# A decoder layer on eight cores: earlier bias rows, finer GpSimd pieces, a new order of calls and fewer full matmuls at the head

### What does this kernel compute?

```python
# mixer, per head h, 16 channels, state 64
logA = W_logA x + b_logA ; XBC = silu(W_XBC x + b_XBC) ; X, Bm, Cm = split(XBC)
cum  = cumsum(logA over tokens)
Y    = sum_j [j <= i] exp(cum_i - cum_j) * (Cm_i . Bm_j) * X_j
x = layernorm(x + ((W_gate x + b_gate) * Y) @ W_out.T + b_out)
# cross attention, 16 heads of 16, padded context tokens masked out
q = x @ q_w + q_b ; k, v = split(ctx @ kv_w + kv_b)
x = layernorm(x + softmax(mask(q k^T * 16**-0.5)) v @ proj_w + proj_b)
# feed-forward, 1024 wide
x = layernorm(x + relu(x @ W1 + b1) @ W2 + b2)
```

### What does the change do?

The bias rows are zeroed by GpSimd in two parts, and loaded in two parts by the sync queue, the first ahead of everything else there; the transfer of block 4 moves to ScalarE's queue. GpSimd's low parts of the weights, and its residual bias add, are cut into pieces of half the size or less. VectorE's adds in front of the norms, its gate product, its three attention pieces and the feed-forward's low part become calls of their own. All four call lists and the banks are set anew. The head has 4 full matmuls in place of 12, and the one between the early calls is gone; one in the attention stage stays.

```diff
 # TensorE
-                pe.wait_ge(w1_rest, 2)
+                pe.wait_ge(w1_rest, 4)
...
-                pe.wait_ge(w2_rest, 2)
+                pe.wait_ge(w2_rest, 4)
...
-            fill(0, 12)
+            fill(0, 4)
             tok(4, 0, 2)
             tok(0, 4, 6)
             tok(1, 0, 2)
-            tok(2, 4, 6)
-            bc(0, 0, 0, 2)
-            keys(4)
-            tok(3, 0, 6)
-            fill(5, 1)
-            tok(5, 2, 4)
-            tok(6, 0, 6)
-            values(2)
-            cum(0, 3)
-            gate(0, 4)
-            bc(0, 1, 0, 6)
+            cum(0, 4)
+            tok(2, 0, 6)
+            bc(0, 0, 2, 4)
+            keys(0)
+            tok(3, 6, 2)
+            tok(5, 0, 4)
+            gate(0, 6)
+            values(7)
+            gate(1, 6)
+            tok(6, 0, 2)
+            bc(0, 1, 4, 6)
+            cum(1, 0)
+            cum(2, 1)
             tok(7, 2, 4)
...
 # ScalarE
-            def load_rows():
-                act.wait_ge(br_zero, 1)
-                for r in range(2):
-                    eng.dma_start(braw[r:r + 97:32, :], a["brow"]).then_inc(ld_br, DMA)
+            def load_x(t):
+                eng.dma_start(xt[:, t, :, :], a["xt"][t]).then_inc(ld_x[t], DMA)
...
             start()
-            load_rows()
+            load_x(4)
             silu_table()
...
 # VectorE
                 eng.memset(ones, 1.0).then_inc(one, 1)
-                eng.memset(braw[0:98, :], 0.0).then_inc(br_zero, 1)
...
-            def norm_stats(k, n, bk, resid, r):
+            def norm_add(k, n, bk, resid, r):
+                eng.tensor_tensor(r, bk[:, 0:D], resid, ALU.add).then_inc(ln_add[k], 1)
+
+            def norm_stats(k, n, r):
                 s_ = st[:, k, n, :]
-                eng.tensor_tensor(r, bk[:, 0:D], resid, ALU.add).then_inc(ln_add[k], 1)
...
 # GpSimd
+            def rows_zero():
+                eng.memset(braw[0:98, 0:ROW], 0.0).then_inc(br_zero, 1)
+                eng.memset(braw[0:98, ROW:], 0.0).then_inc(br_zero, 1)
...
             def w1_lo(k):
+                k, c = k // 2, slice(512 * (k % 2), 512 * (k % 2) + 512)
                 pool.wait_ge(w1_top, 1)
-                eng.tensor_tensor(w1l[:, k, :], w1r[:, k, :], w1h[:, k, :].bitcast(F), ALU.subtract).then_inc(w1_rest, 1)
+                eng.tensor_tensor(w1l[:, k, c], w1r[:, k, c], w1h[:, k, c].bitcast(F), ALU.subtract).then_inc(w1_rest, 1)
...
-                k = slice(4 * k, 4 * k + 4)
+                k = slice(2 * k, 2 * k + 2)
...
-            def x_resid():
+            def x_resid(n):
                 pool.wait_ge(ld_b, DMA)
                 pool.wait_ge(ld_xr, DMA)
-                eng.tensor_tensor(xr[:, :, :], xr[:, :, :], bo.unsqueeze(1).to_broadcast([128, NT, D]), ALU.add).then_inc(x_bias, 1)
+                eng.tensor_tensor(xr[:, n, :], xr[:, n, :], bo, ALU.add).then_inc(x_bias, 1)
...
+            x_resid(0)
+            x_resid(1)
+            w1_lo(0)
+            w1_lo(1)
             decayed_pre()
             decay(0, 0)
             decay(0, 1)
+            w1_lo(2)
+            w1_lo(3)
             decay(1, 0)
-            x_resid()
             decay(1, 1)
-            w1_lo(0)
+            decay(2, 0)
+            x_resid(2)
             rstd(0, 0)
...
             rstd(2, 1)
+            x2_bias(3)
             rstd(2, 2)
-            x2_bias(3)
             rstd(2, 3)
 # SyncE
+            def load_rows():
+                sp.wait_ge(br_zero, 1)
+                for r in range(2):
+                    eng.dma_start(braw[r:r + 97:32, 0:ROW], a["brow"][:, 0:ROW]).then_inc(ld_br, DMA)
...
-            load_x(4)
+            load_rows()
             load_x(0)
             load_x(5)
             load_wb()
+            load_rows2()
             load_x(1)
...
             load_w1()
+            rows(0)
             load_resid()
-            rows(0)
             rows(1)
```

More of the change, by code:

```diff
@@ L191, in build @@
         ld_x, ld_wt, ld_wb, ld_wg = [sem(f"ld_x{t}") for t in range(NP + NT)], sem("ld_wt"), sem("ld_wb"), sem("ld_wg")
-        ld_br, br_zero, br_top, br_rest, br2_top, br2_rest = (
-            sem("ld_br"), sem("br_zero"), sem("br_top"), sem("br_rest"), sem("br2_top"), sem("br2_rest"))
+        ld_br, ld_br2, br_zero, br_top, br_rest, br2_top, br2_rest = (
+            sem("ld_br"), sem("ld_br2"), sem("br_zero"), sem("br_top"), sem("br_rest"), sem("br2_top"), sem("br2_rest"))
         ld_w, ld_b, ld_kv, ld_xr, ld_w1, ld_w2 = sem("ld_w"), sem("ld_b"), sem("ld_kv"), sem("ld_xr"), sem("ld_w1"), sem("ld_w2")
@@ L632, in _ @@
[L632 to L639, removed]
-            score(1, 4)
-            mx_turn(2, 0)
+            diff(0, 0, 2)
+            diff(0, 1, 4)
+            bc(1, 0, 0, 6)
+            gmat(0, 0, 2)
+            pre_state(4)
+            ecum(1, 5)
+            cum(3, 0)
+            gmat(0, 1, 2)
+            diff(1, 0, 6)
@@ new lines, in _ @@
+            state_turn(0, 4)
+            diff(1, 1, 0)
+            state_in(0, 5)
+            inter(0, 2)
+            y(0, 3)
+            gmat(1, 0, 4)
+            state_turn(1, 0)
+            gmat(1, 1, 6)
+            diff(2, 0, 0)
+            bc(1, 1, 2, 4)
+            diff(2, 1, 0)
+            inter(1, 6)
+            y(1, 7)
+            out_proj(0, 6)
+            ecum(2, 7)
+            out_proj(1, 2)
+            gmat(2, 0, 3)
+            state_in(1, 2)
+            diff(3, 0, 5)
@@ new lines, in _ @@
+            gmat(2, 1, 0)
+            state_turn(2, 2)
+            x1_turn(0, 5)
+            gmat(3, 0, 6)
+            x1_turn(1, 3)
+            query(0, 2)
+            inter(2, 0)
+            y(2, 1)
+            state_in(2, 0)
+            score_max(0, 2)
+            query(1, 0)
+            out_proj(2, 1)
+            mx_turn(0, 0)
+            diff(3, 1, 2)
+            score_max(1, 4)
+            state_turn(3, 0)
+            ecum(3, 1)
+            gmat(3, 1, 2)
+            score(0, 4)
@@ L642, in _ @@
+            mx_turn(1, 0)
+            x1_turn(2, 1)
+            inter(3, 2)
+            y(3, 3)
+            query(2, 0)
+            score(1, 4)
+            out_proj(3, 0)
+            pv(0, 1)
+            score_max(2, 2)
+            x1_turn(3, 0)
+            pv(1, 6)
+            mx_turn(2, 7)
+            query(3, 0)
+            attn_proj(0, 7)
             score_max(3, 0)
             score(2, 4)
-            attn_proj(0, 0)
+            attn_proj(1, 0)
             mx_turn(3, 1)
-            pv(1, 2)
@@ L666, in _ @@
[L666 to L669, removed]
+            fill(2, 1)
+            score(3, 0)
+            x2_turn(0, 4)
+            pv(2, 5)
+            x2_turn(1, 6)
+            pv(3, 7)
+            attn_proj(2, 5)
+            ffn1(0, 0, 0)
+            attn_proj(3, 2)
+            ffn1(0, 1, 6)
+            x2_turn(2, 2)
+            ffn1(0, 2, 4)
+            x2_turn(3, 3)
+            ffn1(0, 3, 0)
+            ffn1(1, 0, 2)
+            ffn1(1, 1, 6)
@@ L671, in _ @@
+            ffn1(1, 2, 0)
+            ffn2(0, 4)
+            ffn1(1, 3, 2)
+            ffn2(1, 0)
+            ffn2(2, 1)
+            ffn2(3, 0)
         @block.scalar
@@ L801, in _ @@
             tok(1, 0)
+            cum_hi(0)
             tok(1, 1)
@@ L810, in _ @@
             tok(5, 1)
+            w1_hi()
             tok(6, 0)
             tok(6, 1)
-            cum_hi(0)
-            w1_hi()
             bc(0, 1, 0)
+            cum_hi(1)
+            bc(0, 1, 1)
             tok(7, 0)
-            bc(0, 1, 1)
-            cum_hi(1)
+            cum_hi(2)
             tok(7, 1)
@@ L828, in _ @@
             bc(1, 0, 0)
+            bc(1, 0, 1)
             cum_hi(3)
-            bc(1, 0, 1)
             exp_table()
+            ecum(1)
+            state_turn(0)
             exp_diff(1, 0)
-            ecum(2)
-            state_turn(0)
             exp_diff(1, 1)
+            state_turn(1)
+            exp_diff(2, 0)
             silu_table()
             bc(1, 1, 0)
-            state_turn(1)
             bc(1, 1, 1)
             exp_table()
-            exp_diff(2, 0)
             exp_diff(2, 1)
+            ecum(2)
+            exp_diff(3, 0)
+            x1_turn(0)
             state_turn(2)
-            x1_turn(0)
-            exp_diff(3, 0)
             query(0)
-            ecum(3)
+            x1_turn(1)
+            query(1)
+            mx_turn(0)
             exp_diff(3, 1)
             state_turn(3)
-            mx_turn(0)
-            x1_turn(1)
+            ecum(3)
             p_soft(0, 0)
+            mx_turn(1)
+            x1_turn(2)
             p_soft(0, 1)
-            query(1)
-            x1_turn(2)
+            query(2)
+            p_soft(1, 0)
+            p_soft(1, 1)
             p_sum(0)
+            w2_hi()
             x1_turn(3)
-            query(2)
-            mx_turn(1)
+            mx_turn(2)
+            p_sum(1)
             query(3)
-            p_soft(1, 0)
-            mx_turn(2)
-            p_soft(1, 1)
             p_soft(2, 0)
```

(177 more changed lines are left out.)

66 lines of the change are left out of this document (removed).

### What did one profiled run look like?

One profiled execution on the slowest core, in us unless ns is written; L12 is line 12 of the kernel. 1 busy time (PEld: TensorE's weight loads), 2 busy tenths in 40 slices (PEclk: granted clock), 3 DMA queues, 4 the chain that ended last, 5 costly groups with the idle time before them and its releaser, 6 DMA issues.

```text
span 126.8 us, 3551 instructions; the slowest of 8 cores (124.8 to 126.8 us)
## 1 busy us (share of the span) xinstructions
PE 112.0 (88%) x1510; PEld 92.4 (73%) x1510; DVE 74.6 (59%) x172; ACT 68.1 (54%) x117; POOL 44.0 (35%) x61
## 2 busy tenths in 40 slices
PE   6936999998999993999999999699799997999950
PEld 5615969776878881778878879577557997999940
DVE  2013443134424569696798576357779949996581
ACT  0405755599999886536152806646822874970000
POOL 6840000000094598066337010006444395005241
PEclk9995555579999999599999999999999999999998
DMA  3999990005000000000000370000000000000121
GB/s 105 159 271 278 285 353 21 0 0 173 4 6 9 6 5 3 0 0 5 3 5 0 54 282 5 0 5 0 5 0 0 0 5 0 0 3 5 41 82 42
DMA packets 3504, 7.04 MB, mean 56 GB/s; under 512 B 536, under 2 KB 2584, under 8 KB 3232
## 3 DMA queue, kind: packets, MB, share of 16 engines
q1 hardware_dynamic: 3328, 6.58, 17.8%
q10 hardware_dynamic: 160, 0.23, 0.7%
HBM read 6.22 MB, written 0.52 MB: 53 GB/s over the span
## 4 chain that ended last, share of the span: by engine, by line
PE 62%; DVE 17%; ACT 8%; DMA 5%; issue 4%; POOL 2%; ACTq 1%; POOLq 0%; DVEq 0%
PE banks L543 7%; PE banks L374 6%; PE banks L532 6%; DMA b_raw<-in_brow 5%; PE banks L273 5%; PE banks L425 4%; PE banks L327 3%; PE banks L442 3%; PE banks L385 3%; PE banks L512 3%; PE banks L397 2%; DVE bx_main L1027 2%; PE banks L364 2%; DVE y_turned L1000 2%; DVE hidden L1090 2%
## 5 line engine op out<-in xcount | busy, mean ns | idle before, releaser
L1278 POOL TENSOR_TENSOR ln<-ln,w_tok 128x1 f32<-128x1 f32 x12 | 6.9, 574 | 40.0 <-DVE ln L1022 40.0
L532 PE MATMUL banks<-x_turned,w_top 128*128 128x256 f32 x64 | 12.1, 289 | 0.7 <-DVE bx_main L1087 0.7
L719 ACT ACTIVATE decay<-banks 128x1024 f32<-128x1024 f32 x8 | 8.1, 1035 | 7.0 <-PE banks L364 7.0
L751 ACT ACTIVATE bx_prefix<-banks,n_valid 77x1024 f32<-77x1024 f32 x8 | 8.7, 1108 | 5.9 <-PE banks L485 5.9
L543 PE MATMUL banks<-w_top,hidden 128*128 128x256 f32 x64 | 11.8, 283 | 0.0
L1248 POOL TENSOR_TENSOR xd_prefix<-bx_prefix,decay_prefix 128x512 f32<-128x512 f32 x1 | 1.6, 1619 | 27.2 <-ACT decay_prefix L698 27.2
L983 DVE TENSOR_TENSOR decay<-banks,decay 128x1024 f32<-128x1024 f32 x8 | 9.8, 1221 | 2.2 <-POOL decay L1271 1.2
L1271 POOL TENSOR_SCALAR_AFFINE_SELECT decay<-decay 128x1016 f32<-128x1016 f32 x8 | 9.0, 1125 | 5.4 <-ACT decay L719 5.4
L273 PE MATMUL banks<-w_tok,x_turned 32*128 32x178 f32 (+1 forms) x128 | 10.5, 465 | 0.3 <-DVE la L954 0.3
L532 PEld LDWEIGHTS banks<-x_turned,w_top 128*128 128x128 f32 x64 | 10.0, 191 | 0.9 <-issue 0.9
L543 PEld LDWEIGHTS banks<-w_top,hidden 128*128 128x128 f32 x64 | 10.1, 192 | 0.0
(11 more groups left out here) (142 smaller groups left out, 267.4 us busy)
## 6 DMA issues: line engine op xcount, KB each, us to landing
w_raw<-in_w SPq DMA_DIRECT2D x2, 1024.0 KB, 8.4
x_turned<-in_xt SPq DMA_DIRECT2D x8, 128.0 KB, 5.4
w<-in_w SPq DMA_DIRECT2D x1, 768.0 KB, 8.5
kv_w<-in_kvw SPq DMA_DIRECT2D x1, 512.0 KB, 5.9
x_resid<-in_x SPq DMA_DIRECT2D x1, 512.0 KB, 4.1
out<-xd_prefix SPq DMA_DIRECT2D x4, 128.0 KB, 1.7
b<-in_b SPq DMA_DIRECT2D x1, 384.0 KB, 9.3
w_bc<-in_wb SPq DMA_DIRECT2D x1, 256.0 KB, 6.1
```

The source lines that it names most:

```text
L532: last = eng.matmul(bk[:, BANK * i:BANK * i + GW], w[:, kk, 128 * m:128 * m + 128], ut[:, x, g, kk, :], start=kk == x == 0 and w is w1h, s ...
L719: eng.activation(E[:, h % 4, :, :, :].rearrange("p r q t -> p (r q t)"), b_diff[h], ACT.Exp).then_inc(decay_exp, 1)
L751: eng.activation(PT[:, n % 2, 2 * d:2 * d + 2, :, :].rearrange("p q e t -> p (q e t)"), b_s[n][0:S, 2 * BANK * d:2 * BANK * d + 2 * BANK], ...
L1278: eng.tensor_tensor(s_[:, 9:10], s_[:, 8:9], mhalf, ALU.pow).then_inc(ln_rstd[k], 1)
```

### How long did it take before?

| what | before |
|---|---|
| median of 3 runs | 128.8 us (128.33 to 137.2) |
| the profiled execution | 128.58 us, its span 126.8 us on the slowest core |
| spans of the 8 cores | 124.8 to 126.8 us |
| granted TensorE clock, mean | 0.914 to 0.927 |
| TensorE busy | 112.0 us (88%), 1510 matmuls |
| VectorE, ScalarE, GpSimd busy | 74.6, 68.1, 44.0 us |
| full matmuls of `fill` | 14, 6.8 us busy, 642 ns each |
| low parts of the weights on GpSimd | 4 pieces of 128x1024, about 2.4 us each |

### What did the forecast say?

Up to about 25 us the start and TensorE's clock were taken to bound the kernel, then busy TensorE, only its stalls gainable. Gains 3.5 + 0.5 + 2.0 + 0.5 = 6.5 us, less 0.5 us, gave 122.8 us, range 119.5 to 127.3 us.

### Did it help?

Faster: a run takes 2.7% less time than it did.

The changed kernel takes 125.0 us (median of 4 runs, 124.6 to 125.26); the kernel before, on the same chip, takes 128.56 us. The ratio is 0.9732, with a 95% interval of 0.9685 to 0.9779: 2.7% faster.

A forecast was written before the change was run, and what follows sets the result against it.

The forecast's parts named there:

- the middle: Two light VectorE pieces on TensorE's path, slow beside GpSimd, now cut and moved: 2.0 us of 4.4 us excess back.
- the head: Kernel start: bias rows landing earlier, 3.5 us, and the lone full matmul between the early calls dropped, 0.5 us.
- the tail: Last norm's chain: a GpSimd bias add of 0.71 us moves ahead of it, 0.5 us gained.
- The bias rows come 3.5 us earlier: Kernel start: rows issued at about 2 us land near 5.2 us, not 9.03 us; gain 3.5 us, an estimate.
- The clock falls earlier and comes back earlier by as much: TensorE's clock, half speed until about 25 us before, returns to full earlier by about the head's gain.
- The lone full matmul: Kernel start: the one full matmul between the early calls is removed, counted as 0.5 us.
- The feared case: Kernel start: TensorE too idle, clock back some 10 us later, about 132 us; slower by over 2% had chance 0.07.
- new collisions: Whole kernel: 0.5 us taken off the summed gain for new collisions.

### Why was the prediction right in its direction and too large in its size?

The forecast was 122.8 us (119.5 to 127.3) and the time is 125.0 us; 5.8 us of gain were expected from 128.6 us, 3.6 us came. That the time fell into the range is in part luck: the middle gave twice what was put down for it, the head a third and the tail nothing, and the changed kernel loses about 1.9 us elsewhere.

The main cause of the gain is that three light VectorE pieces, which took 2.59, 2.45 and 2.41 us while GpSimd ran 128x1024 elementwise pieces on SBUF, take 0.42, 0.41 and 0.7 to 1.2 us in the changed kernel, and that the clock loss behind the first of them is gone. Cutting GpSimd's pieces in four in the kernel before, and nothing else, gave a ratio of 0.9674 (0.9589 to 0.976), as much as the whole change at 0.9732 (0.9685 to 0.9779). The changed kernel with its weight pieces whole again, at the new places, took 124.0 us: in the change it is the place that does it, and not the cut. The rule behind it is in the Trainium skill, "SBUF — State Buffer", section "Who interferes with whom": a VectorE instruction with two SBUF inputs, or in a two-port mode, and a GpSimd one that reads SBUF exclude each other, and the one that comes second waits for the whole of the first. The traces agree: the two-input product took 2.59 us beside a GpSimd piece of 2.35 us, and a VectorE product with one input in PSUM took its usual 1.22 us beside one of 2.38 us.

Step by step:

- **The bias rows come 3.5 us earlier, worth 3.5 us.** The start was right (first bias matmul 2.9 us earlier in the median of the cores, 3.95 us between the slowest core of each), its worth was not. The early transfers alone in the kernel before gave a ratio of 0.991, 1.2 us. This term was mis-sized, and what it overlooked is the next wait in line: in that kernel TensorE stood idle for 1.7 to 3.8 us on every core ahead of the context keys, whose transfers land near 16 us, and began them only 0.9 us earlier than before (16.8 us in place of 17.7 us). One reading under it was wrong too, without a consequence: the bias rows stood on ScalarE's queue, behind the token weights, and not behind two token blocks.
- **The clock falls earlier and comes back earlier by as much.** It came back 3.9 us earlier in the median of the cores (23.2 us in place of 27.1 us), about as forecast, but on the slowest one only 0.8 us (26.2 us in place of 27.0 us). What the forecast did not have is that it falls again. All eight cores of the changed kernel had a second half-speed stretch of 3.4 or 6.8 us that began between 28.8 and 33.6 us; on the slowest, from 33 to 40 us, sixteen weight loads of the next projection took 1.43 us in place of 0.78 us. It goes with the new order of the calls: on every core of the four profiled kernels with the new order there is one between 25 and 43 us, and on no core of the four with the old order between 30 and 47 us.
- **The lone full matmul was worth 0.5 us.** That one by itself was not tried. For those at the head, eight put back gave 124.75 us in place of 125.0 us, with overlapping intervals: their number made no difference that could be measured. The feared case, that TensorE would be too idle with four full matmuls to regain its clock before some 10 us later, at 132 us, did not come: the clock was back by 26.2 us on every core.
- **The middle gives 2.0 us of 4.4 us.** The step is that two VectorE pieces of 2.60 and 2.45 us are held up by GpSimd. (Their excess was 4.2 us: the 0.32 us that I compared with is the part of such a piece that lay in the chain, a whole one takes 0.41 us.) The mechanism was right and the size too small: cutting alone returned about 4 us by its ratio (0.0326 x 128.7 = 4.2 us, 3.1 to 5.3 us by the interval). Two things were missing. One is the clock. The first hold-up left TensorE idle for 2.0 us, and on six of the eight cores its clock then stood at half for 3.4 us, so that the stage behind it took 10.8 to 11.1 us in place of 9.4 us; in the kernel with the cut none of the cores lost it. So this one piece cost such a core 1.9 us by itself and 1.6 us by the clock. The other is a third such piece of 2.41 us in the feed-forward part, which I did not count. That TensorE fills some of the rest was right for the second and third: it stood idle for only 0.8 and 0.7 us there.
- **The tail gives 0.5 us.** Nothing came. From the last norm's first VectorE piece to the end of its last one it was 124.68 - 122.32 = 2.36 us before and 121.25 - 118.89 = 2.36 us after. The bias add of 0.71 us stood in the chain of waits ahead of 1.48 us in which GpSimd waited anyway; taken away, that became 2.18 us. A piece in front of an idle stretch of its own engine is not on the path, even if the chain runs through it. That idle stretch, before and after:

```profile
122.17 1.48 issue
```

```profile
118.04 2.18 issue
```

- **0.5 us for new collisions.** Too little. Three quarters of the second weight's low part now lie late in the attention stage and hold a VectorE piece for 1.50 us in place of 0.42 us; with whole pieces at the new places the kernel reached a ratio of 0.9627 (0.9605 to 0.965), 1.1% faster than the change. The kernel before with only the cut in four and the early transfers reached 0.9581 (0.9511 to 0.9652), so that all the rest of the change together costs about 1.5%. Most of that came back with the whole pieces, and what is left is within the noise of the two.

In the profiled executions a part of the gain was also lost to the slowest core: the last matmul started 5.2 us earlier in the median of the cores and 3.4 us earlier on the slowest, and the speeds fell differently on each core. Over all runs the slowest core lay 0.4 to 1.4 us above the median one before and 1.0 to 2.5 us after.

Full speed in the head would not be enough by itself. With 12 full matmuls ahead of the projections it was kept until 15 to 17 us, and lost behind the wait for the context transfers. With that wait also moved behind two more projections the kernel took 127.15 us. Four of its cores kept the full speed until 26 us, and then TensorE stood idle for 4.5 to 5.9 us, because ScalarE had first to wait for a feed-forward weight that landed near 23 us and to split it. So two transfers, landing near 16 and near 23 us, take back what the early start gives, at either speed. Which core loses its full speed early is open: one that kept it and one that lost it had been busy for 2.22 and 2.25 us of the same 3 us. How much of the 1.5% the second half-speed stretch costs was not measured by itself.

### What carries over to other kernels?

Ask of every VectorE instruction far above the median of its line which GpSimd instruction ran beside it; cut that one in small pieces, or put it where VectorE reads PSUM, and try this alone before reordering anything. Where the hold-up leaves TensorE idle, look at its clock in the stretch behind it too. Price an earlier start by the next transfer that the same engine waits for, and by the speed at which the early work will be done, and read that speed from the length of equal matmuls or weight loads, not from the recorded clock alone. Before counting a piece of the chain of waits as gain, look whether the same engine idles right behind it.

### What did the runs show of the hardware?

- The profile gives TensorE's clock as 1.00 in the changed kernel's first 26 us on the slowest core, while sixteen weight loads took 1.25 us, as they did at a recorded 0.50 in the kernel before; mean clocks of two kernels cannot be compared where their first stretch differs in this way.
- In the kernel before, 2.0 us in which TensorE stood idle for a VectorE instruction were followed by a clock at half for 3.4 us on six of eight cores; in the kernel with the early transfers alone, 1.9 us were, on all eight. In the two kernels with GpSimd's pieces cut in four the idle stretch was 0.15 us or less, and the clock fell there on none of the sixteen cores.
- Full speed returned at quite different moments on cores that run the same program: in the changed kernel near 16 us on two cores and between 21 and 26 us on the other six. The Trainium skill, "TensorE: Matmul & The Clock Gate", section "What's actually happening", has the low speed as the default that activity releases; the traces agree in that the changed kernel's first sixteen weight loads took 1.14 us on all eight cores, where they took 0.62 us behind 12 full matmuls in the kernel before. There the clock stood at 0.50 all the same from 12 to 27 us, with TensorE busy for 2.67 to 3.00 us of every 3 us (core 6).
- The wait at a GpSimd piece is for that piece and not for the whole row of them: with pieces of 128x256 the longest hold-up left VectorE's 0.42 us product at 0.70 us.
